# A two-layer convolution block: Y ordered by thirds, the depthwise bands loaded from DRAM, Y's stores issued by ScalarE

**Trace summary.** One profiled execution on the slowest core, in us unless ns is written; L12 is line 12 of the kernel. 1 busy time (PEld: TensorE's weight loads), 2 busy tenths in 40 slices (PEclk: granted clock), 3 DMA queues, 4 the chain that ended last, 5 costly groups with the idle time before them and its releaser, 6 DMA issues.

```text
span 9365.5 us, 192600 instructions
## 1 busy us (share of the span) xinstructions
PE 8124.1 (87%) x68304; PEld 4544.7 (49%) x68304; DVE 5244.5 (56%) x7025; ACT 3764.1 (40%) x5412; POOL 3612.4 (39%) x2637
## 2 busy tenths in 40 slices
PE   1999999999588889898989889898989889898996
PEld 1444444444455555555555555555555555555542
DVE  2222222222467676666767676666767676676752
ACT  0011101110355555555555555555555555555541
POOL 2122212221245444444444454444444444444441
PEclk5999999999799999999999999999999999999998
DMA  5454565453356899989999999999989899998998
GB/s 92 76 95 84 90 107 93 83 93 72 67 145 175 251 255 260 255 254 247 252 259 260 251 259 257 257 258 254 252 257 261 255 253 256 260 252 252 254 298 308
DMA packets 1295484, 1934.06 MB, mean 207 GB/s; under 512 B 113472, under 2 KB 901056, under 8 KB 1278080
## 3 DMA queue, kind: packets, MB, share of 16 engines
q1 hardware_dynamic: 1184000, 1488.38, 64.5%
q10 hardware_dynamic: 110592, 434.16, 14.6%
HBM read 1141.36 MB, written 780.93 MB: 205 GB/s over the span
## 4 chain that ended last, share of the span: by engine, by line
issue 37%; POOL 24%; PE 6%; DVE 3%; ACT 1%; DMA 1%; POOLq 0%; ACTq 0%; SPq 0%; DVEq 0%
POOL gs L878 14%; POOL y L873 7%; POOL xn L867 3%; PE dw L1228 3%; DMA yt<-Y 1%; DVE cw L1036 1%; PE front L1197 1%; PE pd L1247 1%; DVE fx L1075 1%; PE pd L1243 1%; DVE g L1091 1%; PE mid L1213 0%; PE front L1186 0%; DVE f L1067 0%; ACT fx L941 0%
## 5 line engine op out<-in xcount | busy, mean ns | idle before, releaser
L1228 PE MATMUL dw<-ct,cw 128*128 128x363 f16 x18432 | 3205.3, 323 | 0.0
L878 POOL TENSOR_TENSOR gs<-g,gs 128x1104 f16<-128x1104 f32 x768 | 1789.1, 2330 | 2444.1 <-ACT gs L965 2444.1
L1228 PEld LDWEIGHTS dw<-ct,cw 128*128 128x128 f16 x18432 | 1705.2, 99 | 1279.9 <-issue 393.7
L573 PE MATMUL psC<-xn,c_Wc 128*128 (+1 forms) x9216 | 2041.8, 384 | 132.5 <-DVE img L512 89.0
L573 PEld LDWEIGHTS psC<-xn,c_Wc 128*128 128x128 f16 x9216 | 902.2, 98 | 1260.6 <-issue 132.5
L965 ACT ACTIVATE gs<-g 128x1104 f16<-128x1104 f32 x768 | 861.0, 1121 | 1594.4 <-DVE g L1091 1593.3
L873 POOL TENSOR_TENSOR y<-unfolded,y 128x512 f16<-128x512 f32 x752 | 1033.1, 1396 | 1146.7 <-ACT y L953 1146.7
L959 ACT ACTIVATE g<-mid,c_w1g 128x363 f32<-128x363 f32 x2304 | 1170.7, 557 | 561.0 <-PE mid L1213 462.6
L1091 DVE TENSOR_TENSOR g<-dw,g 128x363 f32<-128x363 f32 x2304 | 1196.7, 529 | 250.4 <-PE dw L1228 152.5
L1036 DVE TENSOR_TENSOR cw<-c_tabs,c_cmask 128x1024 f16<-128x1024 f16 x768 | 1142.5, 1488 | 0.0
L512 DVE TENSOR_TENSOR img<-psC,img 128x512 f32<-128x512 f32 x256 | 176.8, 691 | 1578.4 <-PE psC L573 1302.2
(11 more groups left out here) (118 smaller groups left out, 5618.4 us busy)
## 6 DMA issues: line engine op xcount, KB each, us to landing
Gd<-gs ACTq DMA_DIRECT2D x768, 552.0 KB, 7.4
gt<-Gd SPq DMA_DIRECT2D x768, 552.0 KB, 5.9
ct<-Y SPq DMA_DIRECT2D x384, 576.0 KB, 9.5
Y<-y SPq DMA_DIRECT2D x768, 264.0 KB, 9.4
yt<-Y SPq DMA_DIRECT2D x768, 264.0 KB, 7.9
img<-in_x SPq DMA_DIRECT2D x32, 2048.0 KB, 24.2
raw<-in_x SPq DMA_DIRECT2D x64, 1024.0 KB, 18.1
xs<-img SPq DMA_DIRECT2D x128, 512.0 KB, 9.9
```

What stands on the lines that cost most here:

```text
L573: last = nc.tensor.matmul(psC[:, p, :], a["Wc"][:, wi, si * 4 + kw, :], view(xn[b][:], di * (RP + 2) * FR_W + (c * 4 + si) * FR_W + kw, [[ ...
L878: nc.gpsimd.tensor_tensor(gs[S % 3][:, 1], g[S % 2][:], gs[S % 3][:, 0], ALU.subtract).then_inc(glo, 1)
L1228: last = nc.tensor.matmul(dw[:, b, 0:NB], cw[S % 3][:, wi, q, :], view(ct[G % 3][:], s * Y1W + b * NB + (q // 2) * TP + q % 2, [[1, NB]]), ...
```

**Timings so far.**

| | before |
|---|---|
| median of three runs | 9414.4 us |
| profiled execution, its own time | 9367.56 us |
| its span | 9365.5 us |
| granted TensorE clock, mean over the span | 0.954 |
| PE busy | 8124.1 us (87%) |
| DVE busy | 5244.5 us (56%) |
| ACT busy | 3764.1 us (40%) |
| POOL busy | 3612.4 us (39%) |
| DMA moved | 1934.06 MB, mean 207 GB/s |
| queue q1 (issued by SyncE) | 1488.38 MB, 64.5% of 16 engines' span |
| queue q10 (issued by ScalarE) | 434.16 MB, 14.6% |

**Computes.**

```python
# layer 0
x = x + conv4x4(gn(x), W(gates))                       # 64 -> 64 channels
# layer 1
v = conv1x1(gn(x), w_in)                               # 64 -> 192 channels
v = irfft2(rfft2(v in 16x16 patches) * fft_w)          # a filter in each patch: this is Y
x1 = depthwise1x1(v, w1)
x3 = depthwise3x3(v, w3)
x5 = depthwise5x5(v, w5)
g = gelu(x1)
x = x + conv1x1(concat([g * x3, g * x5, x1]), w_out)   # 576 -> 64 channels
```

**Modification.** The band matrices are built by VectorE for the first image only, and each is then also stored to a DRAM tensor `Cd` (48 sections of 256 KB); from the second image on SyncE loads them, three sections ahead, into four buffers. Y lies in DRAM by thirds of the channels (third, then position, then channel) instead of by position alone, which shortens the stride from one position to the next from 24 tiles to 8; the zeroing of its frames follows. `y_store` moves from SyncE to ScalarE, with the same eight transfers, at unit 3 of its step. The second `transform` or `inverse` of a step, and what ScalarE and VectorE do behind it, moves from unit 7 to unit 8.

```diff
--- before.py
+++ after.py
@@ -48,11 +48,14 @@
 SUB = 3
 UNITS = 2 * SUB
 RING = 4
+WB = 4
+BAND = P * 1024
 STEPS = 16 * KC
 STEP_AT = {at: t for t, at in enumerate((H, v) for H in range(1, 16) for v in ((1, 4, 6, 8) if H % 5 == 0 else (4, 6, 8)))}
 Y1G = 16 * Y1W
-Y1P = NG * Y1G + 1184
-Y1N = 16 * Y1P
+Y1P = 8 * Y1G + 1184
+Y1T = 16 * Y1P
+Y1N = KC * Y1T
 GDR = 2 * GW
 GDP = P * GDR + 13472
 XP = 64 * HW + 64
@@ -175,12 +178,11 @@
                                  dram(a["win"], k * C, [[HID, C], [1, C]])).then_inc(blocks_in, 16)
 
             sp.wait_ge(zeroed, 2)
-            rows = HID * 2 // 4
-            for par in range(RING):
+            rows = 8 * 16
+            for third in range(RING * KC):
                 for off, wide in ((0, 34), (1090, Y1W - 1090)):
-                    for q in range(4):
-                        sp.dma_start(dram(a["Y1"], par * Y1N + q * rows * Y1W + off, [[Y1P, 16], [Y1W, rows], [1, wide]]),
-                                     view(zero[:], 0, [[34, rows], [1, wide]], 16)).then_inc(zst, 16)
+                    sp.dma_start(dram(a["Y1"], third * Y1T + off, [[Y1P, 16], [Y1W, rows], [1, wide]]),
+                                 view(zero[:], 0, [[0, rows], [1, wide]], 16)).then_inc(zst, 16)
 
             sp.wait_ge(ev, 13)
             sp.dma_start(dram(a["ws"], 0, [[256, P], [P * 256, 2], [1, 256]]), S[:]).then_inc(s_out, 16)
@@ -189,7 +191,7 @@
                 for t in range(2):
                     sp.dma_start(view(Wo[:], 0, [[1, 1024]], 16, 32 * u + 16 * t),
                                  dram(a["ws"], (32 * t + 16 * u) * 1024, [[1024, 16], [1, 1024]])).then_inc(s_in, 16)
-            sp.wait_ge(zst, 128 * RING)
+            sp.wait_ge(zst, 32 * KC * RING)
 
         @block.gpsimd
         def _(pool):
@@ -619,7 +621,7 @@
         tmp = sb("unfolded", [P, 2, 512])
         y = sb("y", [P, 16, 2, HALF], F16)
         ct = [sb(f"ct{b}", [P, 2, Y1W], F16) for b in range(3)]
-        cw = [sb(f"cw{b}", [P, 2, 4, 128], F16) for b in range(3)]
+        cw = [sb(f"cw{b}", [P, 2, 4, 128], F16) for b in range(WB)]
         g = [sb(f"g{b}", [P, GW]) for b in range(2)]
         gs = [sb(f"gs{b}", [P, 2, GW], F16) for b in range(3)]
         gt = [sb(f"gt{b}", [P, 2, GW], F16) for b in range(KC)]
@@ -656,6 +658,8 @@
         y_out = [sem(f"y_stored{b}") for b in range(2)]
         c_in = [sem(f"tiles_in{b}") for b in range(3)]
         cwr = sem("bands_built")
+        w_out = [sem(f"bands_stored{b}") for b in range(WB)]
+        w_in = [sem(f"bands_in{b}") for b in range(WB)]
         x1 = sem("x1_aligned")
         x1_free = sem("x1_banks_free")
         cv = sem("dw_unit_done")
@@ -755,23 +759,12 @@
                 sp.dma_start(view(xin[:], 0, [[4 * HW, 4], [1, 4 * HW]]),
                              dram(a["xs"], n * XIM + qq * 4 * HW, [[XP, P], [16 * HW, 4], [1, 4 * HW]])).then_inc(x_in, 16)
 
-            def y_store(n, k, half):
-                sp.wait_ge(ylo, filt_no(n, k + 1, 4 * half + 4))
-                sp.sem_inc(issued, 1)
-                for h in range(2):
-                    for s in range(2):
-                        for part in range(2):
-                            sp.dma_start(dram(a["Y1"], (n % RING) * Y1N + k * 8 * Y1G + (2 * part + s) * Y1W + 1 + (16 * h + 8 * half + 1) * TP,
-                                              [[4 * Y1W, 32], [Y1P, 16], [1, HALF // 2]]),
-                                         every_other(y[:], part * HALF + half * (HALF // 2), [[2 * HALF, 16], [1, HALF // 2]],
-                                                     C * h + s)).then_inc(y_out[half], 16)
-
             def tiles(n, G):
                 until(sp, cv, (n * NG + G - 2) * UNITS)
                 for half in range(2):
                     sp.wait_ge(y_out[half], (n * KC + G // 8 + 1) * 128)
                 sp.sem_inc(issued, 1)
-                sp.dma_start(ct[G % 3][:], dram(a["Y1"], (n % RING) * Y1N + G * Y1G,
+                sp.dma_start(ct[G % 3][:], dram(a["Y1"], (n % RING) * Y1N + G // 8 * Y1T + G % 8 * Y1G,
                                                 [[Y1P, 16], [2 * Y1W, 8], [1, 2 * Y1W]])).then_inc(c_in[G % 3], 16)
 
             def operands(n, t):
@@ -786,8 +779,23 @@
                 at = position(it)
                 sp.dma_start(gt[k][:], dram(a["Gd"], (n % RING) * GDN + (k * 16 + at) * GDP,
                                             [[8 * GDR, 16], [GDR, 8], [1, GDR]])).then_inc(d_in[k], 16)
-                sp.dma_start(yt[k][:], dram(a["Y1"], (n % RING) * Y1N + at * Y1P + k * 8 * Y1G + 1 + TP,
+                sp.dma_start(yt[k][:], dram(a["Y1"], (n % RING) * Y1N + k * Y1T + at * Y1P + 1 + TP,
                                             [[8 * Y1W, 16], [Y1W, 8], [1, 32 * TP]])).then_inc(d_in[k], 16)
+
+            def bands_store(S):
+                sp.wait_ge(cwr, S + 1)
+                sp.sem_inc(issued, 1)
+                sp.dma_start(dram(a["Cd"], S * BAND, [[1024, P], [1, 1024]]),
+                             view(cw[S % WB][:], 0, [[1, 1024]])).then_inc(w_out[S % WB], 16)
+
+            def bands_load(n, S):
+                sp.wait_ge(cv, (n * 2 * NG + S + 1 - WB) * SUB)
+                if isinstance(n, int) and n == 1:
+                    for b in range(WB):
+                        sp.wait_ge(w_out[b], 2 * NG // WB * 16 if S == WB - 2 else (2 * NG // WB - 1) * 16)
+                sp.sem_inc(issued, 1)
+                sp.dma_start(view(cw[S % WB][:], 0, [[1, 1024]]),
+                             dram(a["Cd"], S * BAND, [[1024, P], [1, 1024]])).then_inc(w_in[S % WB], 16)
 
             def residual_in(n, i):
                 sp.wait_ge(r_out, (n * 4 + i - 1) * 16 + OPEN * 32)
@@ -807,19 +815,19 @@
                     fn, F = front_of(n, w)
                     for sub in range(3):
                         S = 3 * H + sub
+                        if isinstance(n, int) and n == 0:
+                            bands_store(S)
+                        ahead = S + WB - 1
+                        if ahead >= 2 * NG and after:
+                            bands_load(n + 1, ahead - 2 * NG)
+                        elif ahead < 2 * NG and not (isinstance(n, int) and n == 0):
+                            bands_load(n, ahead)
                         if S % 2 == 0:
                             G = S // 2 + 2
                             if G < NG:
                                 tiles(n, G)
                             elif after:
                                 tiles(n + 1, G - NG)
-                        if h == 0 and sub == 1:
-                            if w == 0 and tr == 0:
-                                y_store(n, 1, 1)
-                            elif tr == 1 and F and has_front:
-                                y_store(fn, F - 1, 0)
-                            elif tr == 0 and w != 2 and (w == 1 or after):
-                                y_store(*((n, 2) if w == 1 else (n + 1, 0)), 1)
                         if proj and H == 0 and sub == 2:
                             for t in range(KC):
                                 operands(n - 1, t)
@@ -840,9 +848,6 @@
 
             for qq in range(4):
                 x_load(0, qq)
-            for k in range(2):
-                for half in range(2 - k):
-                    y_store(0, k, half)
             for G in range(2):
                 tiles(0, G)
             bodies(sp, body)
@@ -909,6 +914,17 @@
                 act.dma_start(dram(a["Gd"], (n % RING) * GDN + G // 8 * 16 * GDP + (G % 8 * 16 + S % 2) * GDR,
                                   [[GDP, 16], [2 * GDR, 8], [1, GDR]]),
                              gs[S % 3][:]).then_inc(g_out[S % 3], 16)
+
+            def y_store(n, k, half):
+                act.wait_ge(ylo, filt_no(n, k + 1, 4 * half + 4))
+                act.sem_inc(issued_act, 1)
+                for h in range(2):
+                    for s in range(2):
+                        for part in range(2):
+                            act.dma_start(dram(a["Y1"], (n % RING) * Y1N + k * Y1T + (2 * part + s) * Y1W + 1 + (16 * h + 8 * half + 1) * TP,
+                                              [[4 * Y1W, 32], [Y1P, 16], [1, HALF // 2]]),
+                                         every_other(y[:], part * HALF + half * (HALF // 2), [[2 * HALF, 16], [1, HALF // 2]],
+                                                     C * h + s)).then_inc(y_out[half], 16)
 
             def scale(n, qq):
                 nc.scalar.activation(co[:], view(a["norm2"][:], n * 2, [[1, 2]]), ACT.Copy).then_inc(co_set, 1)
@@ -978,7 +994,7 @@
                                 gates_store(n, 3 * H - 1)
                             elif not (isinstance(n, int) and n == 0):
                                 gates_store(n - 1, 2 * NG - 1)
-                        if has_front and v in (3, 7):
+                        if has_front and v in (3, 8):
                             (evens if F else spectrum)(*((fn, F, s) if F else (fn, s)))
```

(26 more changed lines are left out.)

**After the run.** Run time went up by 8.8%.

The changed kernel takes 10245.5 us, the median of four runs (10234.69 to 10252.55), against 9418.95 us for the kernel before beside it (four runs, 9407.89 to 9430.02). The ratio is 1.0877, with a 95% interval of 1.0858 to 1.0895. The profiled execution took 10243.22 us, its span is 10241.1 us, 875.6 us more than before. The medians differ by 826.6 us: the profiled execution before was 47 us shorter than the median beside it.

What follows compares the result with a forecast made beforehand. TensorE was taken to set the pace, busy 3786.6 of 4250.0 us, held otherwise mostly by waits for fx. The terms summed as 9414 - 280 + 110 = 9244 us; predicted 9240 us, range 9000 to 9550 us.

Steps and rivals of the forecast that it cites:

- What TensorE waited for: In the steady bodies, the inverse transform's matmuls wait 368.7 us for VectorE's fx; three quarters would go, minus 280 us.
- The reason given first: On in-order VectorE, 720 of 768 band products, 1071 us of busy time, stand ahead of fx; the change removes them.
- The price of the issues: ScalarE stands still 5 to 11 us in each of 96 store batches; charged 1.2 us a batch, plus 110 us.
- The rival that the forecast gave for the other side: Y's stores drain slower, TensorE waits 5 us a batch: 480 us against 280, giving 9610 us; chance of slower 0.32.
- The DMA load: On the DMA queues, band loads add 30 GB/s to 256 GB/s at a share of 0.93; little room, but enough.

**Why the forecast of a faster kernel was wrong.**

**The main cause.** The changed kernel takes 10245.5 us where 9240 us had been forecast, because ScalarE now issues Y's stores eight at a time, and the eight together hold it for about 16 us. The gelu behind them comes late, and TensorE stands still. The place of the stores alone, moved from SyncE to ScalarE in the otherwise unchanged kernel, took it from 9469.96 to 10444.89 us, a ratio of 1.103. That kernel ran once; its profile has the same wait, 1062.2 us before the matmuls that need the gelu. The whole change made 1.0877. With the same stores issued by the same engine one by one, a unit apart, the whole change took 0.9939. The four ways to issue them, the rest of the change being the same:

| Y's stores issued by | eight in one go | one behind each of eight units |
|---|---|---|
| ScalarE | 1.0877 (the change) | 0.9939 |
| SyncE | 1.027 | 0.9743 |

**The accounting.** Of the 875.6 us by which the span of the profiled executions grew (the medians grew by 826.6 us), 89.6 us are busy time of TensorE (8124.1 to 8213.7 us), the rest, 786 us, idle time. The groups of the page before and after (busy, mean ns of one, then idle time before them and the releaser) say where the idle time came from. Before:

```profile
L1197 PE MATMUL front<-c_Bi,fx 128*128 128x128 f16 x9024 | 608.5, 227 | 413.9 <-DVE fx L1075 413.6
L1213 PE MATMUL mid<-ct,c_sel 32*32 32x363 f16 x9216 | 576.9, 326 | 78.1 <-ACT g L959 78.0
L1243 PE MATMUL pd<-yt,c_W 128*64 128x512 f16 x3072 | 501.3, 407 | 128.9 <-DMA yt<-Y 121.7
```

After:

```profile
L1257 PE MATMUL dw<-ct,cw 128*128 128x363 f16 x18432 | 3321.5, 330 | 0.0
L1239 PE MATMUL mid<-ct,c_sel 32*32 32x363 f16 x9216 | 599.1, 336 | 1147.1 <-ACT g L975 1059.6
L1223 PE MATMUL front<-c_Bi,fx 128*128 128x128 f16 x9024 | 576.9, 221 | 192.0 <-DVE fx L1101 191.5
L1272 PE MATMUL pd<-yt,c_W 128*64 128x512 f16 x3072 | 515.4, 417 | 78.3 <-DMA yt<-Y 68.9
```

Plus 1069 us before the matmuls that need ScalarE's gelu, minus 222 us before those that need fx, minus 51 us before those that need a load: 796 us, within 10 us of the idle time that was gained; the groups not shown moved both ways and nearly cancel. The busy time grew at the convolution above all, from 3205.3 to 3321.5 us, while other groups lost some. In the hole that the rows show, TensorE came back at a granted clock of 0.50, the lower of its two levels, and over the span the clock fell from 0.954 to 0.907. That fits the 90 us more of busy time; that the clock is all of it was not tested.

**What TensorE waited for: right, but the gain did not follow.** The forecast named the waits for fx, the filtered spectrum that VectorE hands to the inverse transform, as what held TensorE beside its own work, and took three quarters of 368.7 us, 280 us, to go. In the same view of the changed kernel they fell by 246 us (to 122.6 us). The reason given first, band products standing ahead of fx on VectorE, was not the one: with VectorE building every band, SyncE issuing the stores in bursts, and only the later unit and the new layout in, the waits for fx before those matmuls were down from 413.6 to 182.9 us over the whole span. That kernel was 0.9% faster, not 3%. Its profile has 163 us more of waits for the next step of the same chain (unfolded, which VectorE makes of the inverse transform's output: 58.8 to 221.7 us). Loading the bands in that kernel moved the waits for fx only from 182.9 to 171.9 us, but those for unfolded from 221.7 to 102.9 us: the relief of VectorE was real and came one step further on. It shortened the kernel only where the loads did not hold up others: with bursts of stores on SyncE the band loads made it 340 us longer, with the stores spread on ScalarE they gave 0.6 points. With band loads and the stores spread on SyncE the whole gain came to 235 us (9456.45 to 9221.47 us), near the size of the 280 us, though part of it may be the spread itself, which was not tried on the kernel before.

**The price of the issues: the step that failed.** This is the term of the sum that was too small. The forecast had ScalarE stand for 5 to 11 us a batch, from eight times the minimum and the median issue on SyncE, took ScalarE to be two units (5.8 us) ahead, and charged 1.2 us a batch, 110 us (96 batches would make 115). There are 93 such batches inside the bodies (96 less the three ahead of them). ScalarE's idle time behind its issues, 1492.9 us, makes 16.1 us a batch, and TensorE's added wait for it 1069 / 93 = 11.5 us. The difference, 4.6 us, is the lead that ScalarE had, somewhat under the 5.8 us assumed; with the stores moved alone it comes to 3.1 us (a batch of 13.7 us, and 984 us of added waits, 10.6 us a batch). The standstill was far off. The profile before had most of it: the timeline of SyncE showed the eight issues as one stretch,

```profile
4992.48 12.38 SPq L764 DMA_DIRECT2D Y<-y  x8
```

and the mean over the 93 batches was 13.0 us. Already 12.4 us less a lead of 5.8 us is 6.6 us a batch, 610 us in all, more than twice the forecast gain. The rival that the forecast gave for the other side (11 us or more a batch, 5 of them waited for) had the mechanism and half its size: 480 us against 1069 us.

**How long a batch takes.** From the start of its first issue to the end of its eighth, a batch inside the bodies took on average:

| Y's stores, eight in one go, issued by | bands built by VectorE | bands loaded |
|---|---|---|
| SyncE | 13.0 us (the kernel before); 13.2 us (with the new layout and the later unit) | 15.5 us |
| ScalarE | 13.7 us (the stores moved alone) | 16.0 us (the change) |

So the longer batch goes with the band loads, 2.3 us on either engine, and the move to ScalarE goes with 0.5 to 0.7 us. On SyncE the two kernels of the row differ by the band loads; on ScalarE by the new layout and the later unit too, which made 0.2 us on SyncE. Each mean is of one profiled execution. With the bands loaded, a single issue by SyncE too took up to 6.6 us:

```profile
L768 SPq DMA_DIRECT2D Y<-y x768: 592/1507/6630, 2512.9 to 9337.8; - x192
```

Most of the loss needs no longer batch: the 13.7 us of the kernel with the stores moved alone were enough for 984 us of added waits. What a single issue waits for, the profile does not show. Room among the transfers in flight fits the DMA share of 1.00 to 1.23 while a batch of 17.7 us of the changed kernel was issued, and the median issue's fall from 1.373 to 0.640 us when the stores were spread, but it was not tested by itself. The Trainium skill, "Perfetto Trace Analysis", section "DMA Instruction — HWDGE (DVE, Sync)", says that the recorded span of such an issue holds the wait for the descriptor generator and lasts until all descriptors are generated, and that a DMA engine may begin before that when more are generated than the buffer holds. That one and the same issue took 0.599 us at least and 8.569 us at most agrees with a wait inside the recorded span. The Trainium skill, "DMA: Bandwidth & Descriptors", section "Issuing engines are not separate DMA queues", says that transfers of all issuers run on the same 16 DMA engines, and that the time to issue is usually small relative to the transfer. For one transfer the trace agrees, 1.373 us to issue and 11.3 us until it has landed, both medians; eight in a row come to 16.0 us, and on an engine that computes they are paid for.

**The DMA load: right that there was room, but it hung on the order.** The forecast had the band loads, 30 GB/s more, fit in beside 256 GB/s. With the stores spread on SyncE they did: 294 GB/s at a share of 0.99. In one queue behind bursts of stores they did not, at 269 GB/s: the loads stood behind eight stores, the projection waited 560.7 us for operands, and the kernel took 1.027 with the stores on SyncE. The changed kernel escaped that (68.9 us of such waits) and paid on ScalarE instead.

**What to carry to other kernels.**

Before moving transfers to the queue of an engine that computes, read the whole batch as one stretch of the issuing engine in the timeline (here 12.4 us for eight), not the minimum or median of one issue, and compare it with how far that engine runs ahead of the one that sets the pace (here 3 to 5 us). The difference, times the number of batches, is the first estimate, and it grows when the change adds loads (here from 13.7 to 16.0 us a batch). Spread a burst over the units of work, wherever it is issued: that alone took the change from 1.0877 to 0.9939 on ScalarE, and from 1.027 to 0.9743 on SyncE. The spread stores on SyncE were the best of the four, 2 points ahead of ScalarE's. When a wait vanishes, look for the next link of the same chain, which may take most of it back.

**What the runs showed that was not expected.**

- The issue time of one and the same transfer, 264 KB in 512 rows, goes from 0.599 to 8.569 us within the changed kernel; issued a unit apart its median is 0.640 us, in a burst 1.373 us.
- Loads of 12.6 MB a body cost 3.6 points of the time (1.027 against 0.9913) when they share a queue with bursts of stores, and with the stores spread over eight units the same kernel is at 0.9743.
- After a hole of 14.94 us TensorE came back at a granted clock of 0.50, the lower of its two levels, and four matmuls of the convolution took 1.39 us where eight had taken 1.41 us. Over the whole run a matmul of the convolution took 330 ns on average, from 323 ns.
- Eight issues in a row take 2.3 us longer in the kernels that also load the bands, on SyncE (13.2 to 15.5 us) as on ScalarE (13.7 to 16.0 us).
